# One full-width block transpose and two ScalarE copies replaced by four quarter transposes, in a delta-rule attention and mixture-of-experts kernel

### What is the reference?

```python
def step(S, inp):                       # one token
    qt, kt, vt, at, bt = inp
    ot = jnp.einsum('bhd,bhde->bhe', qt, S)
    ot = ot + D_param[None, :, None] * jnp.sum(qt * kt, -1, keepdims=True) * vt
    kS = jnp.einsum('bhd,bhde->bhe', kt, S)
    S_new = at_ * (S - bt_ * kt[..., :, None] * kS[..., None, :]) + bt_ * kt[..., :, None] * vt[..., None, :]
    return (S_new, ot)
...
x = x + _L0_attn_ref(_layernorm(x, axis=-1), ...)     # causal convolutions, rope, delta rule, gate, Wo
x = x + _L0_ffn_ref(_layernorm(x, axis=-1), ...)      # softmax attention, 16 heads of 8, then 8 experts, top 2
```

### Which lines change?

VectorE no longer transposes X into columns 32 to 63 of Z for all 128 partitions in one instruction. It makes four transposes of 32 partitions each, for row groups 1, 3, 0 and 2 in this order: groups 1 and 3 go to columns 32 to 63, groups 0 and 2 to columns 0 to 31. ScalarE's two copies of row groups 0 and 2 from columns 32 to 63 to columns 0 to 31 are gone, and with them the signal `a_upper` and the waits on it. `v_blk` counts 5 steps after the rows instead of 2; join1 waits for the first of them (XB), and join2 waits, in a line that the diff leaves alone, for the last one (`v_blk.per`).

```diff
-        v_blk = signal("v_blk", 1 + 2 * (SB - 1) + 2)
+        v_blk = signal("v_blk", 1 + 2 * (SB - 1) + 5)
         a_T1 = signal("a_T1", 2)
-        a_upper = signal("a_upper", 2)
...
                 meanwhile(("block", SB - 2))
-                act.wait_ge(v_blk.sem, v_blk.at(i, v_blk.per))
-                for q in (0, 2):
-                    s.copy(Z[ROWS[q], :, 0:SB], Z[ROWS[q], :, SB:2 * SB]).then_inc(a_upper.sem, 1)
                 for half in range(2):
                     act.wait_ge(*full_at(i, ("join1", half)))
...
                     act.wait_ge(*full_at(i, ("join2", half)))
                     ps = bank(("join2", half))
-                    act.wait_ge(a_upper.sem, a_upper.at(i, 2))
...
-                pe.wait_ge(v_blk.sem, v_blk.at(i, v_blk.per - 1))
+                pe.wait_ge(v_blk.sem, v_blk.at(i, v_blk.per - 4))
                 for half in range(2):
                     if reused(i, ("join1", half)):
...
                 pe.wait_ge(p_V.sem, p_V.at(i, 2))
-                pe.wait_ge(a_upper.sem, a_upper.at(i, 2))
                 top, low = slice(0, DH), slice(DH, P)
...
                 v.transpose(XB[:], X[:].rearrange("p t c -> p c t")).then_inc(v_blk.sem, 1)
-                v.transpose(Z[:, :, SB:2 * SB].rearrange("p u t -> p t u"), X[:]).then_inc(v_blk.sem, 1)
+                for q in (1, 3, 0, 2):
+                    off = SB * (q % 2)
+                    v.transpose(Z[ROWS[q], :, off:off + SB].rearrange("p u t -> p t u"), X[ROWS[q]])\
+                        .then_inc(v_blk.sem, 1)
                 low = slice(DH, P)
```

### What did one profiled run look like?

One profiled execution on the slowest core, in us unless ns is written; L12 is line 12 of the kernel. 1 busy time (PEld: TensorE's weight loads), 2 busy tenths in 40 slices (PEclk: granted clock), 3 DMA queues, 4 the chain that ended last, 5 costly groups with the idle time before them and its releaser, 6 DMA issues.

```text
span 7502.6 us, 126199 instructions
## 1 busy us (share of the span) xinstructions
PE 5740.8 (77%) x40448; PEld 4016.3 (54%) x40448; DVE 4544.3 (61%) x11592; ACT 3097.1 (41%) x5669; POOL 2666.4 (36%) x2990
## 2 busy tenths in 40 slices
PE   4777787777877777777788777787777877778777
PEld 3455554555544655545555455554565544555545
DVE  5665556655566555666556765556655566555662
ACT  3444434444344444344443444434444344444343
POOL 3443333433234333344323443333433334333341
PEclk6687776877767777778766677776777767877777
DMA  2000000000000000000000000000000000000000
GB/s 65 2 2 3 3 2 2 3 3 3 3 1 3 3 3 3 2 2 3 3 3 2 2 3 3 3 3 1 3 3 3 3 1 3 3 3 3 2 2 3
DMA packets 26460, 29.73 MB, mean 4 GB/s; under 512 B 4072, under 2 KB 22768, under 8 KB 25328
## 3 DMA queue, kind: packets, MB, share of 16 engines
q1 hardware_dynamic: 25712, 20.49, 0.9%
HBM read 16.29 MB, written 4.19 MB: 3 GB/s over the span
## 4 chain that ended last, share of the span: by engine, by line
PE 39%; issue 30%; POOL 16%; DVE 10%; ACT 3%; POOLq 1%; SPq 0%; DVEq 0%; ACTq 0%; DMA 0%
PE bank L860 39%; POOL NP L590 4%; POOL Gam L618 4%; POOL Gam L615 4%; POOL NP L587 2%; DVE NP L1253 2%; DVE NP L1386 2%; DVE hn L1239 1%; POOL NP L593 1%; PE bank L864 1%; POOL frstd L656 1%; ACT Gam L745 1%; ACT NP L691 1%; DVE Gam L1405 1%; DVE lpp L1273 1%
## 5 line engine op out<-in xcount | busy, mean ns | idle before, releaser
L860 PE MATMUL bank<-QK 64*128 64x256 f32 (+1 forms) x4096 | 1340.9, 455 | 252.1 <-ACT pT L823 100.0
L860 PEld LDWEIGHTS bank<-QK 64*128 64x128 f32 (+1 forms) x4096 | 586.5, 177 | 853.4 <-ACT pT L823 254.3
L1253 DVE SCALAR_TENSOR_TENSOR NP<-bank,conv_w,NP 128x255 f32<-128x255 f32 (+2 forms) x2304 | 929.4, 470 | 78.1 <-ACT NP L691 78.1
L847 ACT ACTIVATE QK<-bank,b 128x256 f32<-128x256 f32 x1024 | 420.0, 471 | 905.6 <-PE bank L860 904.1
L860 PE MATMUL bank<-xnT,Wqkv 128*128 128x256 f32 x1536 | 559.5, 508 | 101.6 <-DVE NP L1253 53.5
L1568 DVE SCALAR_TENSOR_TENSOR moe<-bank,wsel,moe 128x128 f32<-128x128 f32 x512 | 156.0, 346 | 753.9 <-PE bank L860 753.9
L860 PE MATMUL bank<-NP,head_cols 128*32 128x256 f32 x1536 | 209.7, 489 | 513.6 <-POOL NP L587 513.5
L745 ACT COPY Gam<-NP 32x256 f32<-32x256 f32 x512 | 321.2, 627 | 583.6 <-DVE fac L1393 579.1
L860 PE MATMUL bank<-mT,W 128*128 128x256 f32 x2048 | 556.4, 422 | 0.7
L691 ACT ACTIVATE NP<-bank,conv_b,conv_w 128x256 f32<-128x256 f32 x768 | 389.4, 557 | 339.5 <-PE bank L860 339.4
L1377 DVE TENSOR_TENSOR_SCAN Gam<-bank,ident_pad 128x258 f32<-128x258 f32 x512 | 351.7, 691 | 283.1 <-PE bank L860 282.8
(11 more groups left out here) (213 smaller groups left out, 10953.4 us busy)
## 6 DMA issues: line engine op xcount, KB each, us to landing
xin<-in_x SPq DMA_DIRECT2D x33, 128.0 KB, 2.1
out<-moe SPq DMA_DIRECT2D x32, 128.0 KB, 1.8
W<-in_W SPq DMA_DIRECT2D x1, 2048.0 KB
NP<-in_c_q_sel SPq DMA_DIRECT2D x1, 1536.0 KB, 8.4
NP<-in_c_k_sel SPq DMA_DIRECT2D x1, 1536.0 KB, 11.7
NP<-in_c_alpha_sel SPq DMA_DIRECT2D x1, 1024.0 KB, 5.2
Wqkv<-in_Wq SPq DMA_DIRECT2D x1, 512.0 KB, 12.5
Wqkv<-in_Wk SPq DMA_DIRECT2D x1, 512.0 KB, 13.1
```

The lines of the kernel that those rows point to most:

```text
L847: ins = s.activation(h1[:, n % 2, f, :], ps[:, q, :], ACT.Gelu_apprx_tanh, bias=b1[:, n, f:f + 1])
L860: return mm(out_, lhsT, rhs, start=first, stop=last)
L1253: v.scalar_tensor_tensor(acc[:, n % 2, m, j:T], ps[:, m, 0:T - j], conv_w[:, kind, c, PAD - j:KT - j], acc[:, n % 2, m, j:T], ALU.mult, AL ...
```

### What were the times without the change?

| | before |
|---|---|
| median time of 3 runs | 7504.44 us (7501.79 to 7523.25) |
| time of the profiled execution | 7504.44 us |
| its span | 7502.6 us |
| mean granted TensorE clock | 0.733 |
| TensorE matmul busy | 5740.8 us (77%) |
| VectorE busy | 4544.3 us (61%) |
| ScalarE busy | 3097.1 us (41%) |
| GpSimd busy | 2666.4 us (36%) |

### Faster or slower?

New time over old: 1.0124, so slower.

The changed kernel took 7604.94 us (median of 4 runs, 7580.45 to 7622.06), the kernel before 7507.53 us (median of 4, 7501.79 to 7523.25). The ratio is 1.0124 with a 95% interval of 1.0087 to 1.0161: slower by 65 to 121 us. The profiled execution of the changed kernel, a fifth one beside these four, took 7579.47 us, with a span of 7577.7 us, 75.1 us over the span before.

What follows compares the result with a forecast made beforehand. The prediction took one chain of engines at the block join to set the pace, with join2 waiting for four serial transposes: 32 batches x 2.04 = 65 us more, giving 7570 us, between 7535 and 7590; slower at 0.85.

Steps and rivals of the forecast that it cites:

- A quarter transpose costs as much as the whole one: VectorE's transposes into Z: each 32-row quarter was estimated to cost the 1.89 us of the whole 128-row one.
- The break-even: Cost of a 32-row transpose at which the change neither gains nor loses: put at about 1.3 us each.
- overlap of 0.09 us: VectorE's transposes: each quarter was assumed to start 0.09 us before the one ahead ends, so all four end at 7303.77.
- Join2 must wait for all four: TensorE's second product waits for VectorE's last signal, though reading only the first two quarters; start near 7303.90 instead of 7301.86.
- VectorE's longer work costs nothing besides: VectorE idled 8.29 us before its next operation (L1519), so 5.5 us of extra work adds no further cost.
- The ScalarE copies set the old start: Before join2: ScalarE's row-group copies (2.11 us) delay the T1 copies; without them T1 is ready near 7299.8 and 7301.8.
- its way to a faster kernel: If a 32-row transpose cost a quarter (0.47 us), T1 would set join2's start near 7299.9: 62 us gained, 7442 us.
- The size of the delay: Join2 in each batch: a start 2.04 us later, 65 us over 32 batches.
- the sum: Whole kernel: 32 batches x 2.04 = 65 us more, giving 7570 us.
- No clock is there to lose: TensorE around join2 runs at a granted clock of 0.50 (1.2 GHz) on both sides, so no clock loss was counted.

Runs made afterwards that it cites:

- The second comparison: The changed kernel run again, unaltered, beside ten runs of the kernel before on the same chip: 7590.35 us against 7524.15 us, ratio 1.0076.

### Why was the prediction right in its direction and mechanism and 35 us short?

**The main cause.** The changed kernel is slower (1.0124, 1.0087 to 1.0161, and 1.0076, 1.0048 to 1.0103, in two comparisons) because the second TensorE product of the block join, join2, waits for the last of four transposes which VectorE makes one after the other, where it waited before for one transpose and a detour over ScalarE. Counted from the start of the transpose ahead of the changed ones (into the tile XB), join2 starts after 9.85 us instead of 7.20, 2.65 us later, which is 85 us over the 32 batches. Two kernels show it. With VectorE's work unchanged and join2 waiting for only the two transposes that it reads, 3.86 us a batch went away and the kernel was faster than before (0.9952, 0.9935 to 0.9970). With the old kernel and its ScalarE copies, and just three transposes more in front of join2, it was as slow as the changed one (1.0117, 1.0094 to 1.0141; its join stage took 14.58 us, that of the changed kernel 14.67).

**A quarter transpose costs as much as the whole one: right.** The prediction took 1.89 us for 32 rows, from an operation that took 0.69 us on 64 and on 128 rows. Measured were 1893 ns for 32 rows and 1892 for 128, both with 1024 elements along a row, so four instructions of a quarter of the rows took four times as long. The break-even was put at about 1.3 us for each; by the prediction's own overlap of 0.09 us it comes out at 1.38, and 1.89 is far above either.

**Join2 must wait for all four, by a wait that the edit left alone, though it reads only the first two: right.** TensorE's wait for the new transposes sums up to 118.4 us in 30 batches, up to 4.0 us each, in place of 42.0 us for the T1 copies (ScalarE's copies of the first product, which join2 reads). That VectorE's longer work costs nothing besides was right too: with the same four transposes and only join2's wait moved, the kernel was faster than before.

**The ScalarE copies set the old start: right, but with VectorE late this is worth nothing.** T1 was ready at 7371.84 and 7373.66 in the changed kernel, join2 started at 7376.40. With one full transpose first and only two quarters behind it, off the path of join2, the removed detour was worth 1.47 us a batch, and the kernel ran at 0.9910 (0.9884 to 0.9936) of the time before. The prediction priced its way to a faster kernel, in which join2 waits for nothing but the T1 copies, at 1.95 us a batch, 62 us in all, with join2 starting near 7299.9. That reading was wrong: the first product, join1, keeps TensorE until 7300.55, and TensorE's idle time in front of join2 was only 1.31 us.

**The size of the delay: mis-sized, 2.04 us a batch forecast, 2.65 measured.** This is the term of the sum that failed. Three quantities were taken from the kernel before and did not carry over. The first quarter was put 0.09 us before the end of the XB transpose; it started 0.03 us behind it (0.12 us). The quarters were assumed to overlap by 0.09 us; the four took 7.67 us in all, not 7.29 (0.38 us). And TensorE began 0.24 us after the last of them, not 0.13 (0.11 us). In sum 0.61 us, 20 us over 32 batches: with the step as measured the sum would have been 7504 + 85 = 7589 us, at the very edge of the stated 7535 to 7590. When the overlap is lost can be read off the rows. A full transpose behind a full one started about 0.08 us early, and a quarter of row group 0 (the first 32 partitions, where a full one starts as well) behind a full one 0.13 us early; a quarter that starts in another row group than the instruction in front started 0.03 us late, both in the changed kernel (group 1 behind XB) and in the old kernel with three transposes more (7387.55, with the full transpose ending at 7387.52). This is so in all 32 batches of each trace. The Trainium skill has this rule on its page VectorE: DVE Perf Modes, section "Two Vector instructions with no wait between them": an instruction whose input or output starts in another group of 32 partitions than the last one's is held until every earlier Vector instruction has finished. The traces agree; in the order 1, 3, 0, 2 each of the four starts in another group than the one in front, and each started 0.03 us late.

**"No clock is there to lose": right for the joins, too narrow for the kernel.** The join stage runs at a granted clock of 0.50 in both kernels. But the prediction put the clock at nothing for the whole kernel, and so allowed nothing for the heads' stage (VectorE's first scan of a sequence up to the transpose of Dg, ahead of the block inversion), whose same instructions took from 32.3 to 42.4 us in single batches of the two kernels. Two such stages, one of the kernel before, one of the changed kernel (width us, busy us and count of PE, PEld, DVE, ACT, POOL, granted clock, DMA share, GB/s):

```profile
3740.90:3782.40 41.50, 41.12 (x125) 24.56 (x124) 25.57 (x57) 13.38 (x25) 7.03 (x5) 0.58 0.00 1
```

```profile
3781.40:3815.80 34.40, 33.31 (x129) 20.81 (x129) 25.12 (x56) 13.22 (x25) 6.98 (x5) 0.75 0.00 1
```

The same work took 41.5 us at a mean granted clock of 0.58 and 34.4 us at 0.75. TensorE was busy for 99% and 97% of them, so this is not a stage that starved. The mean of the two levels (1.2 and 2.4 GHz) over a kernel shifts from run to run: ten runs of the unchanged kernel lie between 7470.93 us (mean clock 0.740) and 7552.51 us (0.722), and the two slowest runs of the changed kernel, 7618.54 and 7622.06 us, had 0.720 and 0.719, its two fastest, 7579.47 and 7580.45, had 0.731 and 0.732. The Trainium skill, page TensorE: Matmul & The Clock Gate, section "What's actually happening", says that the window in which the chip looks at TensorE's activity runs freely and does not start with the kernel; these runs fit in that the same kernel gets different clocks, but none shows the window itself. So the median of 7604.94 us is the 7507.53 us of the kernel before, the delay of 85 us, which gives near 7592 us, and some 12 us that I put down to the clock by those figures. Of the 35 us missed, 20 are then the mis-sized delay, 3 the kernel before (7507.53 with a fourth run, 7504.44 in the prediction) and 12 this rest. The second comparison was on the other side, 66 us between its medians. That split is read from clocks beside times, not from an experiment that held the clock.

### What carries over to other kernels?

In these runs VectorE took as long for a transpose of 32 rows as of 128 (1.89 us) and as long for an elementwise operation on 64 rows as on 128 (0.69 us). Splitting one such instruction by partitions multiplies its cost, so it pays only where nobody waits for the later pieces, and each change of the starting row group cost the overlap with the instruction in front as well. When a producer is split into pieces, look at every wait on its last count: here one wait left at the total made the loss, and moving it to the pieces really read turned the loss (1.008 to 1.012) into a gain (0.995), one full instruction for the consumer in a hurry and quarters for the late one into more (0.991).

### What did the runs show of the hardware?

- A transpose of 1024 float32 elements a row took 1.89 us on 32 rows and on 128 when one side was strided, and 1.25 us where both sides were contiguous (the transpose of Dg, 1246 ns).
- Transposes on VectorE that start in the same row group as the one in front started 0.07 to 0.14 us before its end; those that start in another started 0.03 us after it. From end to end a full one behind a full one took 1.81 us, the quarter that started 0.13 us early 1.87, and a late one 1.92.
- TensorE began 0.24 us after the last transpose of 32 rows, in the two kernels where join2 waits for it, and 0.15 us after that of 128 rows (XB). The reason for the difference was not looked into.
- The same stage took 32.3 to 42.4 us in single batches of the two kernels, longer in the batch with the lower granted clock, with TensorE busy for 99% and 97% of it in the two batches shown. The unchanged kernel's ten runs spread over 1.1%, the fastest at the highest and the slowest at the lowest mean clock.
